# Quantization ranges of q, k and v: two half chunks in one PSUM bank, nine maxima of four banks an image instead of ten

### Which function is being tuned?

```python
def fq(x, axis=None):                      # int8 fake quantization, per tensor or per row
    amax = jnp.max(jnp.abs(x)) if axis is None else jnp.max(jnp.abs(x), axis=others, keepdims=True)
    scale = jnp.maximum(amax, 1e-12) / 127.0
    return jnp.clip(jnp.round(x / scale), -128, 127) * scale

# x: (16, 192, 56, 56); 8 x 8 windows of 7 x 7 pixels, 192 channels, 12 heads of 16
xw  = x as (16 * 64 windows, 49, 192)
qkv = fq(xw) @ fq(Wqkv, axis=0).T + bqkv   # 576 outputs a pixel: q, k, v of 192 each
q, k, v = split(qkv, 3)
q, k, v = fq(q * 16 ** -0.5), fq(k), fq(v) # needs max|q|, max|k|, max|v| over everything
attn = fq(fq(q @ k.T) + fq(bias, axis=0)); out = softmax(attn) @ v   # and so on
```

### What was edited?

Two neighbouring bands (b, b + 1) now make a pair of 9 banks instead of 10. The four whole chunks of both bands keep a bank each. The half chunk (64 outputs) of band b is written to partitions 0 to 63 of the ninth bank and that of band b + 1 to partitions 64 to 127 of the same bank, each by two matmuls with 64 weight columns. An image takes 36 banks, 9 groups of four; as 9 is odd, the half of PSUM in which an image begins alternates. The maxima at the end are picked apart by the new layout, and the scale of the half chunk is copied to the upper 64 partitions.

```diff
-    STEPS = NWIN * NCH
+    PAIR = 2 * (NCH - 1) + 1
+    STEPS = NWIN // 2 * PAIR
...
-            pool.wait_ge(ch1, 12)
+            pool.wait_ge(ch1, 14)
...
                     for n in range(STEPS):
-                        b, j, gg = n // NCH, n % NCH, n // GRP
+                        x, gg, slot = n % PAIR, n // GRP, (STEPS * k + n) % 8
                         if n % GRP == 0 and not (first and k == 0 and gg < 2):
                             pe.wait_ge(red, 2 * NG * i + NG * k + gg - 1)
-                        for t in range(2):
-                            rows = CK + NPART if t == 0 else CK
-                            last = nc.tensor.matmul(ps[:, n % 8, 0:BAND], s.wT[t][:, j * P:(j + 1) * P],
-                                                    xi[k][0:rows, t, b * BAND:(b + 1) * BAND], start=t == 0, stop=t == 1)
+                        b, j = n // PAIR * 2 + x % 2, x // 2
+                        whole = j < NCH - 1
+                        for lo, hi, bb in ((0, P, b),) if whole else ((0, 64, b), (64, P, b + 1)):
+                            for t in range(2):
+                                rows = CK + NPART if t == 0 else CK
+                                last = nc.tensor.matmul(ps[lo:hi, slot, 0:BAND], s.wT[t][:, j * P:j * P + hi - lo],
+                                                        xi[k][0:rows, t, bb * BAND:(bb + 1) * BAND], start=t == 0, stop=t == 1,
+                                                        skip_group_check=not whole)
                         if n % GRP == GRP - 1:
                             last.then_inc(mm, 1)
...
-            link(v.memset(sel[0:64, 2, 4:5], 1.0))
+            link(v.memset(sel[:, 2, 4:5], 1.0))
...
-                        v.tensor_reduce(stat[:, gg * GRP:(gg + 1) * GRP], ps[:, gg % 2 * GRP:(gg % 2 + 1) * GRP, 0:BAND], AX.X, ALU.max,
+                        half = (NG * k + gg) % 2
+                        v.tensor_reduce(stat[:, gg * GRP:(gg + 1) * GRP], ps[:, half * GRP:(half + 1) * GRP, 0:BAND], AX.X, ALU.max,
                                         apply_absolute_value=True).then_inc(red, 1)
...
-            link(v.tensor_reduce(amax[:], run[:].rearrange("p (b j) -> p j b", j=NCH), AX.X, ALU.max))
+            paired = run[:].rearrange("p (b x) -> p b x", x=PAIR)
+            link(v.tensor_reduce(amax[:, 0:NCH - 1], paired[:, :, 0:PAIR - 1].rearrange("p b (j o) -> p j b o", o=2), AX.XY, ALU.max))
+            link(v.tensor_reduce(amax[:, NCH - 1:NCH], paired[:, :, PAIR - 1], AX.X, ALU.max))
+            link(v.tensor_copy(s.sw[64:P, NCH - 1:NCH], s.sw[0:64, NCH - 1:NCH]))
```

### Where does the old version spend its time?

The page is one execution under the profiler, slowest core; times in us unless marked ns, Lnnn a source line. Parts: engine busy times, 40 slices in busy tenths (PEclk is TensorE's granted clock), DMA queues, the critical chain, the costliest instruction groups (busy, mean ns, idle before and its releaser), DMA issues. The chain is left out here.

```text
span 5206.8 us, 116329 instructions
## 1 busy us (share of the span) xinstructions
PE 4047.9 (78%) x40394; PEld 2563.9 (49%) x40394; DVE 3995.9 (77%) x6728; ACT 3275.6 (63%) x5602; POOL 1512.0 (29%) x1844
## 2 busy tenths in 40 slices
PE   1687776775787878787746658998589999999999
PEld 1333544543566666666635534444245545455554
DVE  7797999999898989898855540000789999999985
ACT  0675777773788878888736653444456666666663
POOL 0201111111666656666533210000222222222210
PEclk9997778776899999999967779999689999999999
DMA  7773666664333333333257777887222222222222
GB/s 309 204 206 105 156 169 160 164 162 107 86 86 87 83 79 87 86 84 80 60 181 266 274 254 271 291 278 252 69 76 77 93 75 88 85 88 85 83 61 67
DMA packets 227947, 725.14 MB, mean 139 GB/s; under 512 B 30346, under 2 KB 128138, under 8 KB 206794
## 3 DMA queue, kind: packets, MB, share of 16 engines
q1 hardware_dynamic: 203402, 589.58, 38.7%
q0 software_dynamic: 24128, 130.26, 6.9%
HBM read 428.25 MB, written 291.50 MB: 138 GB/s over the span
## 5 line engine op out<-in xcount | busy, mean ns | idle before, releaser
L852 POOL TENSOR_TENSOR exp_lo<-exp,exp_hi 128x294 f16<-128x294 f32 x1024 | 780.6, 786 | 501.0 <-ACT exp_hi L923 498.2
L1614 PE MATMUL out_psum<-gelu_hi,w_parts 128*128 128x448 f16 x2016 | 605.1, 355 | 58.7 <-DVE w_parts L1790 31.4
L1650 ACT ACTIVATE gelu_pair<-h_psum,b_rows,w_unscale 128x448 f32<-128x448 f32 x448 | 324.5, 728 | 413.1 <-PE h_psum L1566 225.8
L929 ACT ACTIVATE attn_int<-p_psum,scalars 128x588 int8<-128x588 f32 x512 | 384.7, 751 | 278.7 <-PE p_psum L455 254.4
L948 DVE SCALAR_TENSOR_TENSOR logit_int<-attn_int,scalars,bias_products 128x588 f16<-128x588 int8 x512 | 504.7, 986 | 70.6 <-ACT attn_int L929 30.8
L1686 DVE BATCH_NORM_STATS2 ln_stats<-z_img 128x6 f32<-128x192 f32 x448 | 125.9, 344 | 558.2 <-DMA z_img<-zd 557.6
L894 PE MATMUL o_psum<-a_v,exp_hi 128*128 128x34 f16 x6144 | 382.9, 179 | 211.4 <-DVE a_o L972 198.5
L1350 PE MATMUL conv_psum<-c_in,toeplitz 128*128 128x448 f16 (+1 forms) x2304 | 467.5, 364 | 64.5 <-DMA dwb<-in_L_conv_dw_b_dram 64.5
L1566 PE MATMUL h_psum<-ln_parts_T,w_hi 128*128 128x448 f16 x2016 | 495.0, 355 | 17.2 <-DVE w_in L1749 15.4
L1614 PE MATMUL out_psum<-gelu_lo,w_parts 128*128 128x448 f16 x1344 | 475.6, 354 | 0.0
L894 PEld LDWEIGHTS o_psum<-a_v,exp_hi 128*128 128x128 f16 x6144 | 340.4, 96 | 270.7 <-issue 200.7
(11 more groups left out here) (313 smaller groups left out, 9721.0 us busy)
## 6 DMA issues: line engine op xcount, KB each, us to landing
k_diag<-kd SPq DMA_DIRECT2D x128, 384.0 KB, 5.1
toeplitz<-gd SPq DMA_DIRECT2D x48, 1024.0 KB, 16.9
yd<-y_out POOLq DMA_DIRECT2D x16, 2880.0 KB, 26.3
c_in<-yd SPq DMA_DIRECT2D x24, 1920.0 KB, 9.4
zd<-c_out POOLq DMA_DIRECT2D x24, 1792.0 KB, 14.0
z_img<-zd SPq DMA_DIRECT2D x16, 2688.0 KB, 9.3
x_chunk<-in_x_dram SPq DMA_DIRECT2D x12, 3136.0 KB, 10.5
x_img<-in_x_dram SPq DMA_DIRECT2D x16, 2352.0 KB, 15.9
```

What stands on the lines that cost most here:

```text
L852: last = nc.gpsimd.tensor_tensor(el[r][:, :, 2 * a, 0:N], src[:, :, a], eh[r][:, :, 2 * a, 0:N], ALU.subtract)
L929: nc.scalar.activation(a1[l % 2][:].rearrange("p (g n) -> p g n", g=G), pp[:, 0:G, 0:HG * N], ACT.Copy, scale=col(s, CP)).then_inc(a1d, 1)
L1614: last = nc.tensor.matmul(po[:, t, 0:TCH], w, hx[:, f, cols], start=f == 0 and x == 0, stop=f == NF - 1 and x == len(steps) - 1)
L1650: nc.scalar.activation(h[y // 2 % 3][:, y % 2], ph[:, y % 3, 0:TCH], ACT.Gelu, scale=k1[:], bias=b1[:, f:f + 1]).then_inc(hd, 1)
```

### How long did it take before?

| what | value |
|---|---|
| median of 3 runs | 5212.44 us |
| profiled execution, its own time | 5209.07 us |
| span of that execution in the profile | 5206.8 us |
| mean granted TensorE clock of the span | 0.903 |
| first and last start of the phase's 160 maxima (L412) | 167.8 and 447.9 us |
| duration of one of them, lowest / median / highest | 1778 / 1785 / 1793 ns |
| granted TensorE clock in every stretch of 20 us from 190 to 450 us | 1.00 |

### What was expected?

VectorE was taken to pace the ranges phase: 27 us saved (1.70 us an image), less 1.0 to 1.36 us an image in heavy groups, left 5 to 11 us gained; forecast 5202 us, between 5184 and 5216.

### What happened to the run time?

New time over old: 0.9963, so close to no change.

The kernel takes 5200.1 us after the change (median of 19 runs, 5186.0 to 5223.7) against 5217.2 us before (median of 19, 5204.4 to 5230.0). The ratio is 0.9963 with a 95% interval of 0.9951 to 0.9974, so 14 to 26 us less (the ratio is an estimate over the runs and not the quotient of the two medians, which lie 17 us apart). The profiled execution took 5202.65 us, its span is 5201.0 us.

What follows compares the result with a forecast made beforehand.

Steps and rivals of the forecast that it cites:

- the half per cent that was given the largest chance: Whole kernel: a time within 0.5% of before, chance 0.83; faster by over 0.5% had 0.13, slower 0.04.
- One reduction an image saved, 27 us: Ranges phase, VectorE: one reduction fewer an image, 16 x 1.70 = 27 us, 0.52%, if TensorE keeps up.
- Most of it lost again in the four groups with ten matmuls: Ranges phase, groups 2, 4, 6, 8: the four cost 1.0 to 1.36 us an image, against 1.70 gained.
- 0.24 to 0.34 us for each of these groups: TensorE refill: ten matmuls take about 1.86 us, over VectorE's 1.70, so each heavy group costs 0.24 to 0.34 us.
- One of four hidden: Shared bank on TensorE: overlapping halves hide one matmul of four, 0.17 us a heavy group; gain 16 to 20 us.
- The strongest rival: Width switch drains the array: 0.55 us a heavy group, 2.2 us an image lost, 5220 us; no separate chance given.
- 219.3 us for 4096 matmuls of 64 columns speaks against overlap: Existing 64-column pairs: 219.3 us for 4096 of 128 columns, 0.0535 us each, taken as speaking against full overlap.
- The loads of x as a small risk: Transfers ScalarE waits for, 19.3 us in all before, might limit the shorter images; given a small chance only.
- 15% less time an image: Ranges phase: the transfers were said to have 15% less time an image after the change.

### Why was the prediction right on the time and wrong on one step?

The prediction was 5202 us, between 5184 and 5216; the kernel measured 5200.1 us, 0.33% under the 5217.2 us of before, inside the half per cent that was given the largest chance (the ratio of the runs is 0.9963). The range also holds the 5212.4 us from which it started, so landing in it says little; the steps say more.

- **One reduction an image saved, 27 us: right.** VectorE paces the phase, with one reduction of four banks every 1.70 us. With nine groups and no narrow matmuls the phase was 27.5 us shorter than before (252.6 us from the first to the last maximum, against 280.1).
- **Most of it lost again in the four groups with ten matmuls, as reduction, refill and reduction follow each other with no room: the missing room is right, "most" is not.** With four wide matmuls in the shared bank, each such group cost 0.33 us, and the wait for TensorE appeared in front of the reduction. In the kernel as changed 11 of the 27 us were lost.
- **0.24 to 0.34 us for each of these groups, as the four narrow matmuls follow each other, 5 to 11 us gained: wrong, the step that failed.** That is the cost of two more matmuls in series, and they are not in series: the two 64-column halves run side by side. Sixteen narrow matmuls took 1.54 us where eight wide ones take 1.52; with both halves put on the same partitions four of them took 0.79 us instead of 0.45. What a shared bank costs is the change of width, about 0.1 us each way: 0.13 us a group if one of the two changes falls into TensorE's wait between groups, 0.22 us if both fall inside the group. Two of each come to 0.7 us an image, 11 us in all, and 27.3 less 11 is, within rounding, the 16.4 us by which the phase got shorter (263.7 against 280.1 us).
- **The time near the measured one** owes something to chance: 10 us of gain, near the top of its own 5 to 11, were taken off 5212.4 us, the median of three runs of before; over 19 runs that median is 5217.2, and the gain 17 us, beyond those 5 to 11. "One of four hidden", 16 to 20 us, was named as the other case; its size came true, its mechanism did not: all the pairs overlap, and the changes of width come on top.
- **The strongest rival, a switch of width that drains the array at 0.55 us a group, for 5220 us: right that the switch costs, wrong in size.** It measured 0.13 to 0.22 us a group, and that is the whole of what the group lost.
- **"219.3 us for 4096 matmuls of 64 columns speaks against overlap": a misreading.** The quotient of busy time and count, 0.0535 us, mixes the overlap with the tail of each burst (a run of matmuls without a pause): by the same quotient the wide matmuls of 128 columns beside them have 233.0 / 2560 = 0.091 us. The trace of before had the answer in its timeline of TensorE in the attention phase:

```profile
1589.55 0.44 PE L903 MATMUL t_psum<-ident_f,logit_int 128*128 128x128 f16 x5
...
1590.45 0.45 PE L879 MATMUL l_psum<-ident_f,neg_max 128*64 128x128 f16 x10
```

  Ten narrow matmuls (eight of 128 and two of 76 columns) take 0.45 us from the first start to the last end, and five wide ones of 128 columns 0.44 us: the narrow ones run in pairs.
- **The loads of x as a small risk: right to keep small, though "15% less time an image" is too much.** The phase got 6% shorter with the change (263.7 of 280.1 us) and 10% shorter without narrow matmuls. ScalarE's wait for the loads grew from 19.3 us to 25.2 and 32.1 us, and in the latter kernel VectorE's period was still 1.70 us.

The main cause of the measured outcome: 16 reductions of 1.70 us are gone, 27.3 us, and 11 us come back since TensorE changes between 128 and 64 columns eight times an image, of which six changes lie inside a group, where the loop between TensorE and VectorE has no slack. With the shared banks moved to the front of the image, into TensorE's waits, the same work had a phase of 253.7 us, 10 us shorter again. The kernel then took 0.9945 of before (0.9926 to 0.9964); this interval overlaps that of the change itself (0.9951 to 0.9974), so that the 10 us are shown in the phase and not in the whole time.

The Trainium skill has both halves of this. Its page "TensorEngine Tiling (Array Packing)", section "Key Properties", says that different tiles can load weights and run matmuls in parallel, and "Changing tiling mode (not just tile) drains the TensorE". This case's traces agree with the first: pairs in different halves took half the time of pairs in the same half. Beside the second they show a gap of about 0.1 us at each change of width; no run here shows whether a drain or something else fills it.

### What carries over to other kernels?

Two 64-column matmuls into different halves of the partitions cost here as much as one of 128 columns, so packing half-empty chunks was free on TensorE here but for the changes of width; gather the narrow ones into one run, and put that run where TensorE waits anyway. Where two engines hand two buffers back and forth, add up the whole loop (here 1.785 + 1.52 of 3.41 us) before assuming that an engine with 10% idle time has room: the extra hundredths of a microsecond in a refill appear in the period, and no named wait of the pacing engine needs to show them: here they stood in its idle time as gaps of 0.04 to 0.14 us with no engine named, and in a smaller overlap of its reductions. To judge whether matmuls overlap, take one burst in the timeline from first start to last end, not busy time divided by count.

### What did the runs show of the hardware that was not expected?

In two kernels TensorE's clock did not rise at the start of this phase, as it does in the others. In the changed kernel the first stretch of matmuls runs at the lower level and the next groups at the higher (timeline of TensorE, start and length in us):

```profile
166.88 6.96 PE L392 MATMUL qkv_psum<-x_int,wqkvT 99*128 99x392 bf16 x26 [27.96 <-ACT x_int L372]
174.15 1.52 PE L392 MATMUL qkv_psum<-x_int,wqkvT 99*128 99x392 bf16 x8 [0.32 <-DVE qkv_stat L418]
```

Twenty-six matmuls in 6.96 us, four of them narrow, then eight in 1.52; the trace records the rise of the granted clock at 172.1 us. When the kernel of before computed every half chunk into both halves of its bank, four narrow matmuls in every fifth bank from the first image on, the matmuls of 392 columns stayed 0.33 us apart, which is 1.2 GHz, for all sixteen images, while TensorE had no idle time from 190 to 590 us. The trace records no rise of the clock before 676.2 us, behind the phase, and the kernel was 3.4% slower; in each of its runs it took between 5389.7 and 5401.3 us. With both half chunks on the same half of the array, the matmuls came to 0.17 us spacing only after more than half of the phase, with the rise on record at 373.1 us. The first mixture, four narrow matmuls in every fifth bank, begun two images later ran at the higher level, granted from 169.1 us to the end of the phase. Narrow matmuls at the start are not enough to keep the clock down: with the four shared banks as the first group of each image, sixteen narrow matmuls opened the phase and the rise came at 172.4 us. What does keep it down was not isolated and stays open; the changed kernel and the one with the shared banks first did not fall into it in any run, their slowest being 5223.7 and 5202.2 us.
